# Four opening layer norms moved into the stage ahead, and a changed wait in the last expert stage

## Chip, cores and metric

The program runs on one core of a Trainium2 chip. The metric is the device time of one execution in microseconds (us), the median of several runs. The five engines are TensorE (PE), VectorE (DVE), ScalarE (ACT), GpSimd (POOL) and SyncE (SP), which issues most of the DMAs.

## What is computed

A small vision transformer of four layers with 16 images of 65 tokens each (1040 tokens, 128 features). Every layer is an attention block and an expert block, each with a residual and a layer norm (without scale) in front:

```python
h = tokenizer(x); h = concat([cls, h])
h = h + L0_attn(_layernorm(h)); h = h + L0_ffn(_layernorm(h))
h = h + L1_attn(_layernorm(h)); h = h + L1_ffn(_layernorm(h))
h = h + L2_attn(_layernorm(h)); h = h + L2_ffn(_layernorm(h))
h = h + L3_attn(_layernorm(h)); h = h + L3_ffn(_layernorm(h))
return h
```

L3_attn norms its input a second time. The expert blocks send each token to two experts (L0: four pairs). In L3_ffn an expert's hidden layer is `silu(x @ w1)`, averaged over the expert's tokens; the mean goes through `w2` and is given to the tokens by their gates.

## The kernel before

The kernel is written engine by engine, in a fixed order, with semaphores. There are nine stages: tokenizer, attention 0, experts 0, and so on to experts 3. `h` (named `zT` or, through a shared slot, `hT` in the rows) and its normed copy `core.x` (`xT`) lie transposed, 128 features by 1040 tokens. A stage is one block with a program for each engine. It ends in `Stage.close` (L91 to L94): semaphores are cleared and all engines meet in a barrier. No instruction of a stage starts before the last of the stage ahead has ended; L93 stands for the barrier in the rows.

**The opening layer norm** is the first thing in each stage and runs over three chunks of columns, `CH` = 348, 346 and 346. In `ln_pe` (L162) PE multiplies each chunk of `h` by a centring matrix into banks 0 to 2 (L168), and the squares by a matrix of 1/128 into banks 3 to 5 (L172): three centrings, then three variances. ACT squares (L181) and takes the reciprocal root (L188; L186 for the second root of attention 3). DVE multiplies (L196, in `ln_dve`; in attention 3 L211 to L217, in `ln_twice_dve`). fp32 matmuls have two records each in the profile. Behind the norm ACT loads the function table that the stage needs (Exp or Silu), and at the end of each stage it loads the one of the reciprocal root.

**What follows the norm.** Attention 2 projects queries and keys, 12 matmuls of 346 columns (L1966); DVE (L2195) and ACT (L2114) take them out of the banks. POOL clears the value tile (L1942), DVE then sets its ones (L2265), and only then norms. Attention 3 makes nine products of the twice-normed chunk (L2360), the three `base` ones first; ACT applies silu (L2422), DVE makes `flat` from the whole base (L2437), and PE's swap (L2368) waits for all nine silus. The expert stages 2 and 3 make ten small gate products, one per tile of 104 tokens (L3021, L3181); top-2, places and token lists follow on DVE, with short parts on PE and POOL.

**The stage ends.** Attention 2 and 3 add their output to `h` by the three `CH` chunks (L2260, L2492). Experts 1 and 2 add it by `BLOCKS` of 4, 4 and 2 token tiles, 416, 416 and 208 columns (L2964, L3123). Expert stage 1 ends on PE with two matmuls that only keep the engine busy (L240, called on L2897).

**The tile loop of the last stage** runs over 32 tiles of 128 token places. POOL gathers the rows of a tile (L578, eight buffers), PE turns them (L682), DVE copies the turned tile (L761), PE makes four products with the expert's weights (L690) into bank 2 or 3, ACT applies silu to the bank (L750) into one of two tiles, and DVE sums that tile over its columns (L3271, `sums`), which raises `r.hid_stored`. In `first` of `tiles_pe` the products of a tile wait for

```python
pe.wait_ge(r.hid_stored, (j + 1) * r.parts)
```

With the two credits given at the start, tile j waits for the sum of tile j-2, which had used the same bank. ACT's silu waits for the same sum before it overwrites its tile (L749). SP loads each expert's first weights, 256 KB, eight tiles ahead.

Of the kernel before, what the change touches and what calls it, by code (L numbers as in the profile page):

```python
# [24 lines left out]
ALU = mybir.AluOpType  # L25
# [3 lines left out]
D = 128  # L29
# [162 lines left out]
def ln_dve(core, dve, n, dst):  # L192
    nc = core.nc
    for c, (o, w) in enumerate(CH):
# [5 lines left out]
def ln_twice_dve(core, dve, n, t, once, twice, least=None):  # L200

    nc = core.nc
    for c, (o, w) in enumerate(CH):
# [411 lines left out]

def block_width(b):
    return BLOCKS[b][1] * TW
# [55 lines left out]
def tiles_pe(core, r, pe, begin=None):  # L675
# [8 lines left out]
    def first(p, b):  # L684
# [3 lines left out]
        pe.wait_ge(r.hid_stored, (j + 1) * r.parts)  # L688
# [1178 lines left out]
def stage_attn2(nc, core):  # L1867
# [47 lines left out]
    with nc.Block() as block:  # L1915
# [41 lines left out]
        def _(pe):  # L1957
# [90 lines left out]
            ln_pe(core, pe, n0, core.h, lambda c: None, first=True)  # L2048
# [57 lines left out]
            mix(2)  # L2106

        @block.scalar
        def _(act):
# [46 lines left out]
            ln_act(core, act, n0)  # L2156
            act.preload_act_table(ACT.Exp)
# [29 lines left out]
            act.preload_act_table(RROOT)  # L2187

        @block.vector
        def _(dve):  # L2190
# [75 lines left out]
            ln_dve(core, dve, n0, core.x)  # L2266
# [36 lines left out]
            residual(2)  # L2303
    st.close()
# [7 lines left out]
def stage_attn3(nc, core):  # L2312
# [6 lines left out]
    xn = sb("xn", [D, T])  # L2319
# [27 lines left out]
    with nc.Block() as block:  # L2347
        @block.tensor
        def _(pe):
            pe.wait_ge(core.small_loaded[7], 16)  # L2350
            ln_pe(core, pe, n0, core.h, lambda c: None, first=True)
# [56 lines left out]
            for c, (c0, cw) in enumerate(CH):  # L2408
# [3 lines left out]
                mm.then_inc(out_ready, 1)  # L2412

        @block.scalar
        def _(act):
            ln_act(core, act, n0, core.nothing)
            act.preload_act_table(ACT.Silu)
# [11 lines left out]
            act.preload_act_table(RROOT)  # L2429

        @block.vector
        def _(dve):

            ln_twice_dve(core, dve, n0, t0, core.x, xn, (core.col("a3_g"), EPS ** -1.5))
# [55 lines left out]
            for c, (c0, cw) in enumerate(CH):  # L2490
                dve.wait_ge(out_ready, c + 1)
                nc.vector.scalar_tensor_tensor(core.h[:, c0:c0 + cw], core.bank[5 + c][:, 0:cw], core.col("a3_bo"),  # L2492
                                               core.h[:, c0:c0 + cw], ALU.add, ALU.add).then_inc(h_added, 1)
    st.close()
# [330 lines left out]
def stage_ffn1(nc, core):  # L2825
# [9 lines left out]
        sem, ["steps", "logits_ready", "diff_ready", "ex_ready", "gates_ready", "total_ready", "gates_turned", "gatesT_copied"])  # L2835
    tot_centred, tot_squared, tot_var, tot_rstd = map(sem, ["tot_centred", "tot_squared", "tot_var", "tot_rstd"])
# [5 lines left out]
    with nc.Block() as block:  # L2842
# [12 lines left out]
        def _(pe):  # L2855
# [41 lines left out]
            keep_warm(core, pe, 4, 2)  # L2897

        @block.scalar
        def _(act):  # L2900
# [32 lines left out]
            root(len(BLOCKS) - 1)  # L2933

        @block.vector
        def _(dve):
# [23 lines left out]
            def finish(b):  # L2960
# [4 lines left out]
                                                    core.h[:, block_cols(b)], ALU.mult, ALU.add))  # L2965

# [8 lines left out]
            finish(len(BLOCKS) - 1)  # L2975
    st.close()
# [3 lines left out]
def stage_ffn2(nc, core):  # L2980
# [20 lines left out]
    with nc.Block() as block:  # L3001
# [13 lines left out]
        def _(pe):  # L3015
            tiles_credit_pe(r, pe)
            pe.wait_ge(core.small_loaded[6], 16)
            ln_pe(core, pe, n0, core.h, lambda c: None, first=True)
# [33 lines left out]
            for b in range(len(BLOCKS)):  # L3052
                pairs_add_pe(core, r, cb, pe, b)

        @block.scalar
        def _(act):
            ln_act(core, act, n0)
            act.preload_act_table(ACT.Silu)
# [17 lines left out]
            for b in range(len(BLOCKS)):  # L3076
                pairs_scale_act(core, r, cb, act, lambda v, i: plain.weight[v][:, i:i + 1], b)

        @block.vector
        def _(dve):  # L3080
# [4 lines left out]
            ln_dve(core, dve, n0, core.x)  # L3085
# [34 lines left out]
            for b in range(len(BLOCKS)):  # L3120
# [3 lines left out]
                                        ALU.add).then_inc(h_added, 1)  # L3124
    st.close()
# [3 lines left out]
def stage_ffn3(nc, core):  # L3129
# [23 lines left out]
              "out_ready", "h_added"])  # L3153
    n0 = core.norms
# [3 lines left out]
    with nc.Block() as block:  # L3158
# [11 lines left out]
        def _(pool):  # L3170
            route_hot_pool(core, r, pool)
# [3 lines left out]
        def _(pe):  # L3175
            tiles_credit_pe(r, pe)
            pe.wait_ge(core.small_loaded[8], 16)
            ln_pe(core, pe, n0, core.h, lambda c: None, first=True)
# [17 lines left out]
            tiles_pe(core, r, pe)  # L3196
            pe.wait_ge(silu_ready, r.nt)
# [24 lines left out]
        def _(act):  # L3222
            ln_act(core, act, n0)
            act.preload_act_table(ACT.Exp)
# [11 lines left out]
        def _(dve):  # L3236
# [6 lines left out]
            step(nc.vector.tensor_tensor(share[:, :, 0:E3], expert.unsqueeze(2).broadcast_to([D, E3, E3]),  # L3243
                                         expert.unsqueeze(1).broadcast_to([D, E3, E3]), ALU.is_equal))
            dve.sem_inc(r.hid_stored, 2)
            ln_dve(core, dve, n0, core.x)
# [6 lines left out]
            dve.sem_inc(diff_ready, 1)  # L3253
            route_tiles_dve(core, r, dve, step)
# [12 lines left out]
            def middle(p, b):  # L3267
                j = p * UN + b
                dve.wait_ge(silu_ready, j + 1)
# [198 lines left out]
```

## Time and profile before

| | us |
|---|---|
| median of 3 runs | 773.23 (763.95 to 775.54) |
| the profiled execution, its own time | 778.43 |
| its span, first to last instruction | 776.6 |
| PE busy | 627.8 (81%) |
| ACT busy | 308.3 (40%) |
| DVE busy | 347.7 (45%) |

The span is what the rows below are timed in. Busy time of PE counts pipelined matmuls, so 81% is not 81% of its peak. The granted TensorE clock is given as a share of 2.4 GHz: 1.00 is the full level and 0.50 the lower one, 1.2 GHz.

### The profile page before, as it was taken

What the parts mean: (1) busy time and instruction counts of PE and PEld (TensorE: products, weight loads), DVE (VectorE), ACT (ScalarE), POOL (GpSimd) and SP (SyncE); (2) the same over time, 40 slices, a digit from 0 to 9 for tenths busy, and PEclk for the clock granted to TensorE, in tenths of its full rate; (3) what the DMA queues carried; (4) which work ended last, traced back from release to release, by engine and by line L of the source; (5) the groups of instructions that cost most, each with busy time, mean ns of one, the idle gap of its engine ahead of it and who ended that gap; (6) DMA issues with size and microseconds to landing.
All of it is one profiled execution on the core that took longest, in us unless ns stands there. A gap on an engine that the chain in (4) does not pass through costs nothing. (4 is left out here: it accounts for less than half of the span.)

```text
span 776.6 us, 17334 instructions
## 1 busy us (share of the span) xinstructions
PE 627.8 (81%) x5925; PEld 478.6 (62%) x5925; DVE 347.7 (45%) x904; ACT 308.3 (40%) x742; POOL 273.7 (35%) x292
## 2 busy tenths in 40 slices
PE   9888896399999998789748995977878757964886
PEld 3344553269999995348638983545567643743775
DVE  0157726942222224544461222553554327655663
ACT  0364325226556664452324552533511225231440
POOL 0000001347765677100036770331277720005740
PEclk9998779559999997999957995975889979885998
DMA  8910000249999961000047932000378320055750
GB/s 283 370 38 3 3 2 21 77 177 331 357 373 342 353 229 48 7 2 3 2 146 272 333 112 65 1 2 21 89 233 265 104 72 1 1 227 157 229 173 29
DMA packets 59179, 107.77 MB, mean 139 GB/s; under 512 B 8003, under 2 KB 35556, under 8 KB 58476
## 3 DMA queue, kind: packets, MB, share of 16 engines
q1 hardware_dynamic: 51692, 92.18, 35.5%
q0 software_dynamic: 7424, 14.73, 6.2%
q8 instruction: 41, 0.67, 0.3%
q14 instruction: 22, 0.18, 0.1%
HBM read 91.49 MB, written 15.39 MB: 138 GB/s over the span
## 5 line engine op out<-in xcount | busy, mean ns | idle before, releaser
L690 PE MATMUL banks<-f_xTt,f_w 128*128 128x128 f32 x1152 | 160.9, 285 | 7.6 <-DVE f_sums L3271 7.6
L690 PEld LDWEIGHTS banks<-f_xTt,f_w 128*128 128x128 f32 x1152 | 146.7, 199 | 11.7 <-issue 9.5
L739 ACT ACTIVATE f_hid<-banks,f_w 128x128 f32<-128x128 f32 x352 | 100.7, 369 | 81.3 <-PE banks L690 80.5
L578 POOL DMA_INDIRECT f_rows<-z_rows,f_ids x96 | 91.1, 949 | 58.7 <-PE banks L682 22.6
L699 PE MATMUL banks<-f_w,f_hid 128*128 128x128 f32 x800 | 109.8, 279 | 0.8 <-DVE f_hid L3110 0.8
L699 PEld LDWEIGHTS banks<-f_w,f_hid 128*128 128x128 f32 x800 | 99.2, 194 | 3.3 <-issue 1.6
L770 DVE COPY f_y<-banks 128x128 f32<-128x128 f32 x112 | 32.6, 291 | 145.3 <-PE banks L699 143.8
L435 POOL TENSOR_TENSOR f_tile_hot<-f_tile_hot,token_h 104x240 f16<-104x240 f16 (+1 forms) x6 | 12.5, 2098 | 165.7 <-DVE f_tile_hot L476 165.7
L750 ACT ACTIVATE f_silu<-banks 128x512 f32<-128x512 f32 (+1 forms) x56 | 28.3, 506 | 77.9 <-PE banks L690 77.9
L682 PE MATMUL banks<-small,f_rows 128*128 128x128 f32 x144 | 42.4, 294 | 18.6 <-DMA f_rows<-twice_rows,f_ids 9.3
L761 DVE COPY f_xTt<-banks 128x128 f32<-128x128 f32 x144 | 40.8, 283 | 31.5 <-PE banks L682 30.0
L589 POOL DMA_INDIRECT f_rows<-twice_rows,f_ids x48 | 47.0, 980 | 17.6 <-issue 11.9
L594 POOL DMA_INDIRECT pair_rows<-f_y,f_to_ids x48 | 47.3, 986 | 16.8 <-issue 10.7
L2615 POOL DMA_INDIRECT f_got<-y_rows,f_slot_i x40 | 39.7, 992 | 14.4 <-issue 11.6
L682 PEld LDWEIGHTS banks<-small,f_rows 128*128 128x128 f32 x144 | 21.4, 149 | 24.3 <-DMA f_rows<-twice_rows,f_ids 12.5
L181 ACT ACTIVATE sq<-banks 128x346 f32<-128x346 f32 (+3 forms) x30 | 13.8, 460 | 49.5 <-PE banks L168 48.1
L3271 DVE TENSOR_REDUCE f_sums<-f_silu 128x512 f32 (+1 forms) x32 | 22.0, 688 | 10.8 <-ACT f_silu L750 10.4
L168 PE MATMUL banks<-zT,small 128*128 128x346 f32 (+1 forms) x42 | 18.4, 582 | 7.8 <-PEq L93 7.6
L670 PE MATMUL banks<-small,f_got 104*128 104x104 f32 x40 | 9.8, 417 | 15.0 <-DVE f_got L662 15.0
L172 PE MATMUL banks<-sq,small 128*128 128x346 f32 (+3 forms) x60 | 21.4, 497 | 0.0
L670 PEld LDWEIGHTS banks<-small,f_got 104*128 104x128 f32 x40 | 9.0, 319 | 17.4 <-DVE f_got L662 16.5
L1131 POOL TENSOR_TENSOR a_above_q<-small,a_q_sum 128x512 f32<-128x512 f32 x4 | 4.3, 1074 | 43.7 <-DVE a_q_sum L1409 43.7
(480 smaller groups left out, 1051.6 us busy)
## 6 DMA issues: line engine op xcount, KB each, us to landing
f_w<-in_f_experts SPq DMA_DIRECT2D x88, 514.0 KB, 4.7
f_w<-in_f_experts SPq DMA_DIRECT2D x24, 384.0 KB, 4.0
f_w<-in_f_w SPq DMA_DIRECT2D x32, 256.0 KB, 3.2
y_rows<-zero SPq DMA_DIRECT2D x1, 4096.0 KB, 23.3
y_rows<-f_y SPq DMA_DIRECT2D x64, 64.0 KB
f_down<-in_f_w SPq DMA_DIRECT2D x1, 4096.0 KB
twice_rows<-f_ztok SPq DMA_DIRECT2D x4, 520.0 KB
f_got<-pair_rows SPq DMA_DIRECT2D x8, 208.0 KB
```

Of the source, the lines that this page charges most:

```text
L578: pool.indirect_dma_start(r.rows[j % r.ring][:], None, core.z_rows, bass.IndirectOffsetOnAxis(ap=r.ids[:, j:j + 1], axis=0)).then_inc(r.ro ...
L589: pool.indirect_dma_start(r.rows[j % r.ring][:], None, core.twice_rows, bass.IndirectOffsetOnAxis(ap=r.ids[:, j:j + 1], axis=0)).then_inc( ...
L594: pool.indirect_dma_start(core.pair_rows, bass.IndirectOffsetOnAxis(ap=r.to_ids[:, j:j + 1], axis=0), r.y[j % r.yb][:], None).then_inc(r.y ...
L682: nc.tensor.transpose(core.bank[b % 2][:, 0:SLOTS], r.rows[b % ring][:], core.w("ident")).then_inc(r.turned, 1)
L690: mm = nc.tensor.matmul(core.bank[2 + b % 2][:, m * SLOTS:(m + 1) * SLOTS], r.w[b % UN][:, m * D:(m + 1) * D], r.xT[b % 2][:], start=True, ...
L699: mm = nc.tensor.matmul(core.bank[4 + b % 2][:, 0:D], r.hid[b % 2][:, m, :], r.w[b % UN][:, (up + m) * D:(up + m + 1) * D], start=(m == 0) ...
L739: nc.scalar.activation(r.hid[b % 2][:, m, :], core.bank[2 + b % 2][:, m * SLOTS:(m + 1) * SLOTS], func, bias=r.w[b][:, 2 * r.hm * D + m:2 ...
L750: core.nc.scalar.activation(silu[b % 2][:], core.bank[2 + b % 2][:, 0:n], ACT.Silu).then_inc(silu_ready, 1)
L761: nc.vector.tensor_copy(r.xT[b % 2][:], core.bank[b % 2][:, 0:SLOTS]).then_inc(r.xT_copied, 1)
L770: nc.vector.tensor_copy(r.y[b % r.yb][:], core.bank[4 + b % 2][:, 0:D]).then_inc(r.y_out, 1)
L2615: pool.indirect_dma_start(cb.got[v][i][:], None, r.y_rows, bass.IndirectOffsetOnAxis(ap=r.slot_i[:, at:at + 1], axis=0)).then_inc(got_load ...
L3271: nc.vector.tensor_reduce(sums[:, :, bass.ds(j, 1)].rearrange("p m a -> p (m a)"), silu[b % 2][:].rearrange("p (m s) -> p m s", m=MT), AX, ...
```

## The change

The opening norm of attention 2, experts 2, attention 3 and experts 3 is issued in the stage ahead, behind its last work, and with it the load of the next stage's function table. The order on PE is centre 0, centre 1, variance 0, variance 1, centre 2, variance 2. Chunks are those by which `h` is added: `BLOCK_CH` (416, 416, 208) behind expert stages, `CH` behind attentions. The second normed copy of attention 3 goes to `core.sq2`. The two matmuls on L2897 go. In the last stage PE waits for the silu instead of the sum, and the clearing of two tiles moves from DVE to POOL, with one DVE instruction (L3243) put later.

```diff
+def next_ln_pe(core, pe, n, added, ch):
+    def centre(c):
+        o, w = ch[c]
+        pe.wait_ge(added, c + 1)
+        nc.tensor.matmul(core.bank[c][:, 0:w], core.w("centre"), core.h[:, o:o + w], ...).then_inc(core.ln_centred, 1)
+    def variance(c):
+        pe.wait_ge(core.ln_squared, n + c + 1)
+        nc.tensor.matmul(core.bank[3 + c][:, 0:w], core.w("mean"), core.sq[:, o:o + w], ...).then_inc(core.ln_var, 1)
+    centre(0); centre(1); variance(0); variance(1); centre(2); variance(2)
+def next_ln_act(core, act, n, ch, twice=None):
+    square(0); square(1); root(0); root(1); square(2); root(2)
+BLOCK_CH = [(i * TW, n * TW) for i, n in BLOCKS]
 def first(p, b):                       # in tiles_pe
-        pe.wait_ge(r.hid_stored, (j + 1) * r.parts)
+        if up_read is None:
+            pe.wait_ge(r.hid_stored, (j + 1) * r.parts)
+        else:
+            pe.wait_ge(up_read, j + 1)
 # stage_attn2, stage_ffn2, stage_attn3, stage_ffn3, at the start
-            ln_pe(core, pe, n0, core.h, lambda c: None, first=True)
-            ln_act(core, act, n0)
-            act.preload_act_table(ACT.Exp)         # Silu in ffn2 and attn3
-            ln_dve(core, dve, n0, core.x)          # ln_twice_dve in attn3
 # stage_ffn1, at the end (attn2, ffn2, attn3 alike)
-            keep_warm(core, pe, 4, 2)
+            next_ln_pe(core, pe, core.norms, h_added, BLOCK_CH)
+            next_ln_act(core, act, core.norms, BLOCK_CH)
+            act.preload_act_table(ACT.Exp)
+                dve.sem_inc(h_added, 1)            # in finish(b)
+            ln_dve(core, dve, core.norms, core.x, ch=BLOCK_CH)
 # stage_ffn3
+            nc.gpsimd.memset(share[:], 0.0).then_inc(cleared, 1)
+            nc.gpsimd.memset(gates_wide[:], 0.0).then_inc(cleared, 1)
-            step(nc.vector.memset(gates_wide[:], 0.0))
-            step(nc.vector.memset(share[:], 0.0))
-            step(nc.vector.tensor_tensor(share[:, :, 0:E3], ..., ALU.is_equal))
+            dve.wait_ge(cleared, 2)                # behind diff_ready
+            step(nc.vector.tensor_tensor(share[:, :, 0:E3], ..., ALU.is_equal))
-            tiles_pe(core, r, pe)
+            tiles_pe(core, r, pe, up_read=silu_ready)
+            act.sem_inc(silu_ready, 2)
-                dve.wait_ge(silu_ready, j + 1)
+                dve.wait_ge(silu_ready, j + 3)
```

## Rows read from the trace of the kernel before

**Rows 1.** Timeline, end of attention 3 and start of experts 3: start, us, engine, line
```profile
682.72 2.34 PE L2410 MATMUL banks<-a_vec,small 128*128 128x346 f32 x5
685.10 0.58 DVE L2492 SCALAR_TENSOR_TENSOR zT<-banks,small,zT 128x346 f32<-128x346 f32 x1 [0.98 <-PE banks L2410]
686.73 1.99 PE L168 MATMUL banks<-zT,small 128*128 128x348 f32 x6 [1.67 <-PEq L93]
687.59 1.62 ACT L181 ACTIVATE sq<-banks 128x348 f32<-128x348 f32 x3 [10.78 <-PE banks L168]
688.56 1.91 PE L172 MATMUL banks<-sq,small 128*128 128x348 f32 x6
689.41 1.65 ACT L188 ACTIVATE rstd<-banks,eps 128x348 f32<-128x348 f32 x3 [0.19 <-PE banks L172]
689.99 1.62 DVE L196 TENSOR_TENSOR xT<-banks,rstd 128x348 f32<-128x348 f32 x3 [0.22 <-ACT rstd L188]
690.57 2.01 PE L3181 MATMUL banks<-small,xT 128*104 128x16 f32 x20
```

**Rows 2.** Timeline, end of attention 2 and start of experts 2
```profile
539.72 0.58 DVE L2260 SCALAR_TENSOR_TENSOR zT<-banks,small,zT 128x346 f32<-128x346 f32 x1 [2.00 <-PE banks L2044]
541.48 3.81 PE L168 MATMUL banks<-zT,small 128*128 128x348 f32 x6 [1.79 <-PEq L93]
548.10 2.25 PE L3021 MATMUL banks<-small,xT 128*104 128x8 f32 x20
```

**Rows 3.** Timeline, end of experts 1 and start of attention 2
```profile
486.05 1.88 PE L240 MATMUL banks<-small 128*128 128x512 f32 x4
487.20 0.43 DVE L2964 SCALAR_TENSOR_TENSOR zT<-f_total,small,zT 128x208 f32<-128x208 f32 x1
489.01 1.99 PE L168 MATMUL banks<-zT,small 128*128 128x348 f32 x6 [1.08 <-PEq L93]
491.01 0.35 DVE L2265 MEMSET a_v<- 64x64 f32 x2 [3.37 <-POOL a_v L1942]
492.84 7.26 PE L1966 MATMUL banks<-xT,small 128*128 128x348 f32 x24
```

**Rows 4.** Timeline, end of experts 2 and start of attention 3
```profile
636.18 1.19 PE L670 MATMUL banks<-small,f_got 104*128 104x104 f32 x4 [0.94 <-DVE f_got L662]
647.75 1.54 ACT L2422 ACTIVATE a_base<-banks,small 128x348 f32<-128x348 f32 x3
652.84 1.58 PE L2368 MATMUL banks<-a_flat,small 128*128 128x390 f32 x4 [0.64 <-ACT a_gate L2422]
```

**Rows 5.** Windows: busy us of PE, PEld, DVE, ACT, POOL, then granted clock, DMA
```profile
487.90:489.00 1.10, 0.03 (x1) 0.02 (x1) 0.00 (x0) 0.00 (x0) 0.03 (x1) 1.00 0.00 0
697.40:698.20 0.80, 0.00 (x0) 0.00 (x0) 0.69 (x2) 0.00 (x0) 0.00 (x0) 0.77 0.10 28
541.20:547.20 6.00, 5.72 (x10) 3.53 (x11) 0.47 (x5) 1.93 (x4) 0.00 (x0) 0.50 0.24 70
```

**Rows 6.** Groups by line, 720 to 760: busy us, mean ns | idle before
```profile
L690 PE MATMUL banks<-f_xTt,f_w 128*128 128x128 f32 x228 | 31.6, 283 | 7.6 <-DVE f_sums L3271 7.6
```

**Rows 7.** Timeline of the same loop: gathers and products, first, a pair, last
```profile
709.18 1.01 POOL L578 DMA_INDIRECT f_rows<-z_rows,f_ids  x1 [1.84 <-DVE f_ids L504]
714.18 0.48 PE L682 MATMUL banks<-small,f_rows 128*128 128x128 f32 x1 [1.16 <-DMA f_rows<-z_rows,f_ids]
731.39 1.13 PE L690 MATMUL banks<-f_xTt,f_w 128*128 128x128 f32 x8 [0.53 <-DVE f_sums L3271]
748.01 0.94 POOL L578 DMA_INDIRECT f_rows<-z_rows,f_ids  x1 [0.30 <-PE banks L682]
759.52 1.13 PE L690 MATMUL banks<-f_xTt,f_w 128*128 128x128 f32 x8 [0.57 <-DVE f_sums L3271]
```

**Rows 8.** Timeline of ACT in experts 2, around a table load
```profile
619.70 1.28 ACT L3072 ACT_TABLE_LOAD   x1
621.00 0.31 ACT L3072 ACTIVATE f_plainweight<-f_plainbest 104x10 f32<-104x10 f32 x2
```

More of the change, by code:

```diff
@@ L189, in ln_act, with square, root, ln_dve @@
                              bias=core.eps[:, 0:1]).then_inc(core.ln_rstd, 1)
-def ln_dve(core, dve, n, dst):
+def next_ln_pe(core, pe, n, added, ch):
     nc = core.nc
-    for c, (o, w) in enumerate(CH):
+    def centre(c):
+        o, w = ch[c]
+        pe.wait_ge(added, c + 1)
+        nc.tensor.matmul(core.bank[c][:, 0:w], core.w("centre"), core.h[:, o:o + w],
+                         start=True, stop=True).then_inc(core.ln_centred, 1)
+    def variance(c):
+        o, w = ch[c]
+        pe.wait_ge(core.ln_squared, n + c + 1)
+        nc.tensor.matmul(core.bank[3 + c][:, 0:w], core.w("mean"), core.sq[:, o:o + w],
+                         start=True, stop=True).then_inc(core.ln_var, 1)
+    centre(0)
+    centre(1)
+    variance(0)
+    variance(1)
+    centre(2)
+    variance(2)
+def next_ln_act(core, act, n, ch, twice=None):
+    nc = core.nc
+    def square(c):
+        o, w = ch[c]
+        act.wait_ge(core.ln_centred, n + c + 1)
+        nc.scalar.activation(core.sq[:, o:o + w], core.bank[c][:, 0:w], ACT.Square).then_inc(core.ln_squared, 1)
+    def root(c):
+        o, w = ch[c]
+        act.wait_ge(core.ln_var, n + c + 1)
+        if twice is not None:
+            nc.scalar.activation(core.rstd2[:, o:o + w], core.bank[3 + c][:, 0:w], RROOT,
+                                 bias=twice[:, 0:1]).then_inc(core.ln_rstd2, 1)
+        nc.scalar.activation(core.rstd[:, o:o + w], core.bank[3 + c][:, 0:w], RROOT,
+                             bias=core.eps[:, 0:1]).then_inc(core.ln_rstd, 1)
+    square(0)
+    square(1)
+    root(0)
+    root(1)
+    square(2)
+    root(2)
+def ln_dve(core, dve, n, dst, ch=CH):
+    nc = core.nc
+    for c, (o, w) in enumerate(ch):
         dve.wait_ge(core.ln_rstd, n + c + 1)
@@ L2106, in _ @@
             mix(2)
+            next_ln_pe(core, pe, core.norms, h_added, CH)
         @block.scalar
@@ L2187, in _ @@
             act.preload_act_table(RROOT)
+            next_ln_act(core, act, core.norms, CH)
+            act.preload_act_table(ACT.Silu)
         @block.vector
@@ L2303, in _ @@
             residual(2)
+            ln_dve(core, dve, core.norms, core.x)
     st.close()
@@ L2412, in _ @@
                 mm.then_inc(out_ready, 1)
+            next_ln_pe(core, pe, core.norms, h_added, CH)
         @block.scalar
         def _(act):
-            ln_act(core, act, n0, core.nothing)
-            act.preload_act_table(ACT.Silu)
             for n, (m, c) in enumerate(ups):
@@ L2493, in _ @@
                                                core.h[:, c0:c0 + cw], ALU.add, ALU.add).then_inc(h_added, 1)
+            ln_dve(core, dve, core.norms, core.x)
     st.close()
@@ L2933, in _ @@
             root(len(BLOCKS) - 1)
+            next_ln_act(core, act, core.norms, BLOCK_CH)
+            act.preload_act_table(ACT.Exp)
         @block.vector
@@ L3053, in _ @@
                 pairs_add_pe(core, r, cb, pe, b)
+            next_ln_pe(core, pe, core.norms, h_added, BLOCK_CH)
         @block.scalar
         def _(act):
-            ln_act(core, act, n0)
-            act.preload_act_table(ACT.Silu)
             route_turn_act(core, r, act)
@@ L3077, in _ @@
                 pairs_scale_act(core, r, cb, act, lambda v, i: plain.weight[v][:, i:i + 1], b)
+            next_ln_act(core, act, core.norms, BLOCK_CH, core.nothing)
+            act.preload_act_table(ACT.Silu)
         @block.vector
```

26 lines of the change are left out of this document (11 added, 15 removed).

## Prediction

> **What bounds the kernel now.** I read the page first: no engine is the bound of the whole, the stages follow each other behind barriers, so what counts is how long each stage's own chain is. Then I read the timeline around the four stage starts that change, and there one sees the same picture each time: PE, DVE and ACT take turns on three chunks, and nothing else runs. From the first centring at 686.73 to the end of the gate products at 692.58 pass 5.85 us, at full clock [rows 1]; from the last addition to `h` to the first centring pass 1.05 us (685.68 to 686.73), the barrier. In experts 2 the same work takes 8.87 us (541.48 to 550.35), because PE ran at half its clock [rows 2, 5]. Last I read the groups of the tile loop and the chain of waits: PE's only idle time before its products is 7.6 us in 15 waits for DVE's sums [rows 6], and two tiles take 2.83 us.
>
> **Part 1, the norm behind an attention (experts 3).** All durations are from [rows 1]. The last output product ends at 685.06; PE can take the next matmul about 0.26 before that (an estimate from six records that take 1.99 where their pitch makes 1.74), so centre 0 starts at 684.8, not at 686.73. After it: centre to square 0.86 (686.73 to 687.59), square to variance 0.58 (its 1.62 for three is a pitch of 0.58), variance to root 0.85, root to product 0.58, product 0.52, each matmul 0.58. In the new order: centre 1 685.4, square 0 685.7, variance 0 686.2, variance 1 686.8, centre 2 687.4 (`h` was ready at 685.68, it waits in PE's queue), square 2 688.3, variance 2 688.8, root 2 689.7, its end 690.25, last product 690.3 to 690.8. Behind root 2 ACT loads the next table, 1.28 [rows 8], to 691.5, and then only arrives at the barrier: 692.6. The ten gate products, which before ran half beside the norm of chunk 2, now stand alone, 2.01: 694.6 against 692.58. **+2.0.** The earlier start gives 1.9, and it pays one barrier (1.05), the load (0.7 past DVE's end), the loss of overlap with the products (1.1) and the changed order (1.0). That barrier is no new one; it was paid ahead of the norm, but PE and DVE had nothing to do then that is saved now.
>
> Experts 2 has the same forms, so **+2.0** at equal clock. Four short settings on DVE, hidden beside the norm before, end well before the 2 us of gate products.
>
> **Part 2, attention 2 behind experts 1.** The chunks of 416, 416 and 208 are added one by one and leave DVE at 485.1, 486.7 and 487.63, the last of them in [rows 3]. PE is free at 485.95 (the two L240 matmuls start at 486.05 and go). ACT's queue holds root 2 of the output norm first. Scaling the durations above by width (416 costs 0.70 a matmul, 208 costs 0.35): centre 0 485.95, square 0 486.9, centre 1 486.75, variance 0 487.55, variance 1 488.35, centre 2 489.05, square 2 489.9, variance 2 490.3, root 2 490.9 to 491.4, last product to 491.8, table load to 492.65, barrier (1.08 after L240's end at 487.93) to 493.7. The projections started at 492.84 [rows 3]: +0.9. POOL's clearing of the value tile takes 1.91 from the stage start and DVE's ones 0.35 behind it (to 491.36, with the stage at 488.97), so the first queries now wait until 2.5 us into the stage; with 1.09 for two, PE misses them at its seventh projection by about 0.2. **+1.1.**
>
> **Part 3, attention 3 behind experts 2.** PE ends its additions at 637.37 and DVE at 637.78 [rows 4]. At the half clock of that stretch, centre 0 637.2, centre 1 638.6, variance 0 640.0, variance 1 641.4, centre 2 642.8, variance 2 644.7, two roots each, last root 646.2, table load 647.5, barrier 648.55. The nine products now run one behind another; the base silus start 0.85 later, 649.4 where they started at 647.75, and, 0.58 apart, end at 651.15 instead of 649.29; nine products of 0.58 and a silu bring the swap to 654.6 from 652.84. Both give **+1.8.**
>
> **Clock.** Before, 1.1 us of idle PE left it at full level (1.00 over 487.9 to 489.0), while 3.8 us or more without a matmul (694.4 to 698.2) ended in a fall, 0.77 in 697.4 to 698.2 [rows 5]. The new gaps between the last variance and the next stage's first matmul are 3.1 us in attention 2, 3.5 in attention 3, 3.2 in experts 3: nearer to the second. Once low, PE had to be busy from 541.48 on and was still at 0.50 up to 547.2 [rows 5], 5.7 us in which it does 2.85 us of full-clock work. So a fall costs attention 2 and 3, whose starts are bound by PE, between 0 and 2.85 each, and experts 3 between 0 and 2.0 (its gate products double). I take half of each, 1.45 + 1.45 + 1.0. In experts 2 the low clock was there before; the centrings now come ahead of the fall, or the gate products behind it, and I take -0.4 (bounds -3.0 and +2.0, the norm at full clock and the gate products at half). **+3.5.** The Trainium skill says the same in "TensorE: Matmul & The Clock Gate", "Why this matters for your kernels": idle gaps between bursts of matmuls bring the clock back down. That rule speaks against taking the L240 matmuls out, and the 3.8 us gap agrees.
>
> **Part 4, the tile loop.** A tile's eight records and the turn of a later one have a pitch of 1.07 us where PE does not wait (731.39 to 732.46) [rows 7]. Taking the sum (0.69) out of the wait leaves product, silu and product: 1.13 + 0.1 + 0.60 per two tiles, no bound. DVE needs 0.69 + 0.29 and two starts of 0.05 per tile, 1.08. What is late next is POOL: its gathers go from 709.18 to 748.01 in 31 steps of 1.252 us [rows 7], at its own pace already. The last one lands 3.7 later (the second, issued at 710.49, was awaited until 714.18), at 751.7; turn and copy take 0.8, so the last tile's products start at 752.5 instead of 759.52. **-7.0**, near the 7.6 that PE idles [rows 6]. The DVE instruction put behind `diff_ready` (0.42) stands beside PE's place products (0.55) and costs 0.1; POOL's clearings (1.6 us by DVE's durations) are done 13 us before POOL's first work.
>
> **Sum.** 1.1 + 2.0 + 1.8 + 2.0 = 6.9 at equal clock, +3.5 clock, +0.1, -7.0: **+3.5** on the profiled 778.43, 781.9. The median shown is 5.2 below that execution, which I carry over: **776.5**.
>
> **Rivals.** *A*, the sum above, 773 to 781 with the clock term of attention 2, attention 3 and experts 3 at none or all. *B*, the clock stays up and the barrier does not wait for ACT's table load: the load's excess goes in four places (0.7 to 0.85 each, 3.0), and 6.9 - 3.0 + 0.1 - 7.0 = -3.0, 770. For it: nothing in the trace shows a table load as the last work of a stage. Against it: ACT's next instruction waits for the load (621.00 behind 620.98) [rows 8]. *C*, slower: the clock falls before each of the four starts and costs its bound, 2.85 + 2.85 + 2.0 + 2.0 = 9.7, so +9.7, 783. Its place is the first PE work behind the barrier; it decides as soon as the clock costs anything, as the other terms add up to 0.0. *D*, the loop gains nothing, as its weights (256 KB a tile, in 1.25 instead of 1.41 us) or the gathers land later: +10.5, 783.5. Against it: the page's slices show DMA at 5 to 7 tenths over the loop. *E*, the norms do hide: all 5.85 less 2.01 saved four times, 15.4, and 7.0: 751. The order of part 1 excludes it, as DVE has nothing else beside the norm. *F*, a switch of tables costs more than its load, as the Trainium skill has it.
>
> For *F*: after a load the next ACT instruction starts within 0.02 [rows 8], which bounds it by nothing below; above, one more load's length at each of four barriers, 5.1, 781.6. The Trainium skill ("ScalarE: Activation LUTs", "What ACT_TABLE_LOAD costs") adds a drain of 1.38 us to each switch to another set; by it the sum would be 5.5 more, an estimate. The trace differs at this load.
>
> **Numbers.** A 0.48, B 0.25, C 0.14, D 0.05, E 0.02, F 0.06. The likeliest is A, 776.5. For 8 in 10 the range takes in B and C with the spread between executions (763.95 to 775.54 before): 765 to 786. Two per cent, 15.5 us, is about what a measurement of this kernel can tell: only E, or C and D together, reach it. Faster 0.03, same 0.93, slower 0.04.
>
> **What would show it.** Gate products of experts 3 ending 2 us or more later against the last output product of attention 3 (7.5 before); the table load ahead of the barrier with PE starting 1.05 behind it; the clock at 0.50 behind the starts of attention 2 and 3; gathers still 1.25 apart and 7 us less between the first and last products of the loop. I am wrong if the barrier ends before the load, or if the loop keeps its 1.41 a tile.

## The result, and the profile after

The changed kernel takes 777.03 us (median of 20 executions, 771.09 to 780.85) beside 774.77 for the kernel before (20 executions, 763.95 to 778.71): ratio 1.0069, 95% interval 1.0036 to 1.0102, or 5.3 us slower (2.8 to 7.9) where the runs are set side by side, 2.3 between the medians, well inside the 2% that count as no change. Ratios here and below leave out the executions that lie more than 1.5% above the fastest of the same kernel. The forecast was 776.5 in 765 to 786. In the profile the loop gained what the sum gave it; the moved norms took that back and somewhat more. In the profiled pair (778.43 and 777.1 us, spans 776.6 and 775.3) this can't be seen in the total, since the clock elsewhere differs; so I compare stretches.

Timeline of the changed kernel, end of attention 3 and start of experts 3, the answer to [rows 1]:
```profile
689.85 0.58 DVE L2545 SCALAR_TENSOR_TENSOR zT<-banks,small,zT 128x346 f32<-128x346 f32 x1 [0.77 <-PE banks L2464]
692.22 0.74 PE L199 MATMUL banks<-zT,small 128*128 128x346 f32 x2
693.51 0.85 PE L205 MATMUL banks<-sq,small 128*128 128x346 f32 x2 [0.55 <-ACT sq L222]
694.40 0.55 ACT L230 ACTIVATE rstd<-banks,eps 128x346 f32<-128x346 f32 x1 [0.94 <-PE banks L205]
694.96 1.28 ACT L2484 ACT_TABLE_LOAD   x1
694.98 0.52 DVE L245 TENSOR_TENSOR xT<-banks,rstd 128x346 f32<-128x346 f32 x1 [1.46 <-ACT rstd L230]
696.94 0.52 POOL L3232 MEMSET f_share<- 128x512 f32 x1 [65.60 <-POOLq L93]
697.43 2.27 PE L3243 MATMUL banks<-small,xT 128*104 128x16 f32 x20 [3.07 <-PEq L93]
```
The last addition to `h` starts at 689.85; centre 2, which needs it (done at 690.43), starts only at 692.22, behind two variances in PE's queue. DVE is done at 695.50, the table at 696.24, and the first instruction of the new stage comes 0.70 behind the load. From that addition to the end of the gate products pass 9.85 us; before, 7.48. The addition stands 4.75 later in this trace than before; with that taken off, centre 2 starts at 687.47, variance 2 at 688.76, root 2 at 689.65, the load ends at 691.49 and the first gate product starts at 692.68, where part 1 had 687.4, 688.8, 689.7, 691.5 and 692.6.

Windows of the changed kernel, with the columns of [rows 5]: attention 2's first projections, experts 2's gate products, the end of experts 2 and the start of attention 3, experts 3's gate products and what follows.
```profile
490.00:491.00 1.00, 0.00 (x0) 0.00 (x0) 0.38 (x1) 1.00 (x1) 0.00 (x0) 0.87 0.00 0
491.00:497.00 6.00, 4.49 (x8) 2.82 (x9) 1.29 (x4) 0.84 (x2) 1.91 (x1) 0.50 0.00 0
549.00:554.00 5.00, 4.75 (x27) 4.76 (x28) 1.38 (x9) 0.18 (x1) 0.00 (x0) 0.50 0.27 85
651.70:654.00 2.30, 2.27 (x4) 1.50 (x5) 0.00 (x0) 0.55 (x1) 0.00 (x0) 0.50 0.00 0
696.00:698.00 2.00, 0.57 (x7) 0.60 (x7) 0.32 (x3) 0.24 (x1) 1.06 (x2) 1.00 0.34 98
698.00:700.00 2.00, 2.00 (x19) 1.99 (x19) 0.26 (x1) 0.00 (x0) 0.56 (x1) 0.74 0.94 328
```
PE works at 1.2 GHz (0.50) just behind three of the four barriers, and falls to it during experts 3's products.

Groups of the tile loop after, and its first and last gather (timeline), the answers to [rows 6, 7]:
```profile
L745 PE MATMUL banks<-f_xTt,f_w 128*128 128x128 f32 x238 | 33.9, 291 | 0.0
L627 POOL DMA_INDIRECT f_rows<-z_rows,f_ids x32 | 30.3, 947 | 11.3 <-issue 8.5 <-DVE f_ids L553 1.8 <-PE banks L734 0.9
L734 PE MATMUL banks<-small,f_rows 128*128 128x128 f32 x31 | 9.9, 320 | 1.6 <-DMA f_rows<-z_rows,f_ids 1.3
```
```profile
716.54 1.02 POOL L627 DMA_INDIRECT f_rows<-z_rows,f_ids  x1 [1.84 <-DVE f_ids L553]
755.36 0.94 POOL L627 DMA_INDIRECT f_rows<-z_rows,f_ids  x1 [0.30 <-issue]
761.97 0.30 PE L3262 MATMUL banks<-small,f_sums 128*128 128x128 f32 x1 [1.57 <-ACT f_silu L805]
```
The 7.6 us of idle before the products are gone, the gathers are 1.252 us apart as before, and PE finishes 6.6 us behind the last of them instead of 14.2. First gather to the turning of the sums: 45.43 us, before 53.04.

Stretches between two fixed instructions, which can be read in every profiled kernel (us, before and after):

- **Attention 2's start** (last output-norm variance to first values product): 14.43, 17.88.
- **Experts 2's start** (last output product to end of gate products): 11.52, 12.19.
- **Experts 2's middle** (end of gate products to last addition to `h`): 87.06, 89.27.
- **Attention 3's start** (last addition to `h` to first rotary swap): 15.43, 17.14.
- **Experts 3's start** (as in the first fence): 7.48, 9.85.
- **Routing of experts 3**, POOL's clearings at its head among it: 16.60, 16.84.
- **Loop**: 53.04, 45.43.

The norms cost 3.45 + 0.67 + 1.71 + 2.37 + 0.24 = 8.4 at the four starts and in the routing, and 2.21 in experts 2's middle, 10.6 together; the loop gives 7.6.

The middle of experts 2 is easily missed, since no instruction of it was changed. Its placing products (L400, in the changed kernel L449) wait in PE's queue behind eight products of 416 columns for the shared expert, and these ran at full clock before and mostly at half in the changed kernel. Windows from the first of the eight to the first placing product, before, after, and in e9 (experiment 7):
```profile
552.36:555.22 2.86, 2.86 (x8) 1.50 (x9) 2.14 (x8) 1.53 (x3) 0.00 (x0) 1.00 0.55 124
555.67:560.19 4.52, 4.52 (x9) 2.30 (x10) 1.44 (x5) 1.53 (x3) 0.00 (x0) 0.63 0.66 163
541.91:547.59 5.68, 5.68 (x9) 2.65 (x10) 2.14 (x8) 1.54 (x3) 0.00 (x0) 0.50 0.67 173
```
The first placing product starts 4.88 behind the end of the gate products before and 7.34 after. In all eight traces with moved norms it is 7.25 to 8.33, in five of the six without them 4.87 or 4.88, and 6.57 in the sixth (e11). The whole middle takes 88.53 to 90.25 with moved norms and 85.90 to 87.34 without.

### The profile page after: what moved, and what is told of

Its sections match the earlier page's. It is cut to its first block and busy times, and to the rows that moved or that the text cites. A ratio compares the mean times of both kernels' runs of the same rounds, so it can differ in the third digit from the quotient of the medians.

```text
span 775.3 us, 17322 instructions
## 1 busy us (share of the span) xinstructions
PE 628.6 (81%) x5921; PEld 480.7 (62%) x5921; DVE 345.7 (45%) x902; ACT 308.1 (40%) x742; POOL 274.7 (35%) x294
## 5 line engine op out<-in xcount | busy, mean ns | idle before, releaser
L722 PE MATMUL banks<-small,f_got 104*128 104x104 f32 x40 | 9.8, 417 | 13.7 <-DVE f_got L714 13.7
L465 PE MATMUL banks<-f_tile_hot,f_in_hot 104*128 104x64 f16 (+2 forms) x100 | 5.4, 206 | 14.9 <-POOL f_tile_hot L484 13.2
L1445 DVE TENSOR_SCALAR a_kx<-banks,small 128x512 f32<-128x512 f32 x16 | 11.2, 746 | 12.0 <-PE banks L1206 12.0
```

## The experiments

Ratios are to runs of the kernel before on the same chip. Experiments 1 to 3, 4 to 6, and 7 and 8 are three comparisons, each with its own runs of the kernel before; a difference across two of them is one of ratios, and its interval combines both. A "dummy" is a 512-column matmul whose result nobody reads, made by the helper that the kernel already had, here called `keep_warm(core, pe, bank, n)`; one takes 0.86 us at full clock. Dummies compute nothing of the output and change nothing in it.

**1. The loop alone** (e1) and **the norms alone** (e2).
```diff
 # e1: kernel before, in the last experts stage
-            tiles_pe(core, r, pe)
-            pe.wait_ge(silu_ready, r.nt)
+            tiles_pe(core, r, pe, up_read=silu_ready)
+            pe.wait_ge(silu_ready, r.nt + 2)
 # e2: the changed kernel with these lines as before
```


> The kernel before with the changed wait of the last tile loop alone; all nine opening norms stay where they were. My theory (the wait gives 7 to 7.6, the moved norms cost about that): 766 to 769 where the kernel before has 774 to 775, ratio 0.990. From the first gather to the turn of the sums 45.4 us, as in the changed kernel, against 53.0 before. Rival (the wait gives its 7 only because the norm and its settings left DVE and POOL): 50 to 53 us there and a ratio near 1.00.

> The changed kernel with the old wait in the last tile loop; all four norms in the stage ahead. My theory: slower than before by 8 (7 to 11), ratio 1.011, about 783; loop 53 us from first gather to the turn of the sums. Rival (the norms are neutral, and the 0.7% is a cost of the new wait in other places): ratio 1.000 to 1.003 and a loop unlike either.

Measured: e1 768.63, ratio 0.9941 (0.9904 to 0.9977), 4.6 us less (1.8 to 7.4). e2 788.72, ratio 1.0179 (1.0129 to 1.0229), 13.9 more (10.0 to 17.7). e1's time lies in the 766 to 769 expected, but its gain is smaller than the 7 to 7.6 behind it, with 7 still inside the interval. In its trace the loop takes 45.71. e2 missed: the price has the right sign but 10.4 was predicted, and in its trace the boundary stretches read 18.35, 12.20, 17.45 and 11.23, or 10.4 above the kernel before's. Another 2.2 are in experts 2's middle (89.23). The changed kernel set beside e1 is a second reading of the norms alone, as both have the new wait: 9.9 more (6.1 to 13.7).

**2. The loads behind the barrier** (e3). All four switches are made at the head of the next stage, where ACT waits anyway.
```diff
             next_ln_act(core, act, core.norms, BLOCK_CH)
-            act.preload_act_table(ACT.Exp)
 # ... and in attention 2's ACT block, ahead of its first work
+            act.preload_act_table(ACT.Exp)
```


> The changed kernel, with the four loads of the next stage's function table taken behind the barrier, to the start of the stage. My theory (the barrier waits for ACT's load): the first PE work of each stage comes 0.7 to 0.85 us earlier, 3.0 in all, of which attention 3 loses up to 0.4 again as its first silu waits for the load: 774.5 if the changed kernel has 777, ratio to it 0.997. Rival (the barrier takes its 1.2 us from DVE's last product, whatever ACT does): first PE work within 0.1 of the changed kernel's distance, attention 3 slower by 0.4, ratio 1.000.

Measured: 776.19, ratio 1.0027 (0.9989 to 1.0066), 3.3 below the changed kernel's ratio, with an interval of 0.7 above to 7.2 below. The stretches between the two kernels are sharper: last variance to first projection 7.36 instead of 8.22, last output product to gate products 7.86 instead of 8.59, last addition to first product of attention 3 9.01 instead of 9.61, and 6.86 instead of 7.58 in experts 3. **Each load held its barrier by 0.6 to 0.86,** 2.9 in all, as expected. Timeline of e3 at attention 2's start:
```profile
488.53 0.38 DVE L245 TENSOR_TENSOR xT<-banks,rstd 128x208 f32<-128x208 f32 x1 [0.79 <-ACT rstd L230]
489.96 1.28 ACT L2211 ACT_TABLE_LOAD   x1 [1.47 <-PEq L93]
490.16 2.47 PE L2021 MATMUL banks<-xT,small 128*128 128x348 f32 x4 [2.13 <-PEq L93]
```
DVE's last product is now the last to arrive (488.91), and PE starts 1.25 behind it while the load runs. But the gate products of experts 3 ran at half clock there (3.62 instead of 2.27), which gave the gain of that stage back and more.

**3. Dummies behind the moved norms** (e4): three behind each last variance.
```diff
             next_ln_pe(core, pe, core.norms, h_added, CH)
+            keep_warm(core, pe, 7, 3)
```


> The changed kernel with three matmuls of 512 columns on PE behind the last variance of each of the four moved norms, into a bank that nobody reads. They compute nothing. My theory (the idle gap ahead of the stages brings the clock down, to the cost of 2.4 us in attention 2, 1.6 in experts 2, 1.4 in attention 3, 0.3 in experts 3): granted clock 1.00 over the gaps and the first 3 us of the stages, 5 us less in all, 772, ratio to the changed kernel 0.993. Rival (the clock falls all the same, or the matmuls at half clock hold the barrier up by 1 to 2 us each): ratio 1.000 to 1.008.

Measured: 771.77, ratio 0.9976 (0.9936 to 1.0015), 7.2 below the changed kernel (3.2 to 11.2). Timeline of e4 at attention 2's start, and its windows there:
```profile
489.27 2.74 PE L289 MATMUL banks<-small 128*128 128x512 f32 x6
493.27 1.99 PE L2021 MATMUL banks<-xT,small 128*128 128x348 f32 x6 [1.26 <-PEq L93]
```
```profile
490.00:493.00 3.00, 2.01 (x5) 0.57 (x3) 0.31 (x1) 1.21 (x1) 0.00 (x0) 1.00 0.00 0
493.00:497.00 4.00, 3.73 (x13) 2.53 (x14) 1.76 (x5) 1.10 (x2) 2.29 (x2) 1.00 0.00 0
```
The dummies delay the first projection by 0.84, yet the values come 7.16 behind it instead of 9.66: **the fall of the clock cost attention 2 2.5 us.** That is also all there was between 7.19 (before) and 9.66: POOL's clearing in front of the first queries costs nothing. In attention 3, first product to swap fell from 7.53 to 6.12; the gate products of experts 2 from 3.60 to 2.12, those of experts 3 from 2.27 to 1.98. The time is what was expected, but not its account: with the delay by the dummies taken in, the four starts are 2.8 shorter together, attention 3 from its first swap to its last addition another 1.6 (30.59 to 28.98), and the rest of the 7.2 is not in them.

**4. The old order** (e5): centre 0, 1, 2, then variance 0, 1, 2, and ACT alike.
```diff
-    variance(0)
-    variance(1)
     centre(2)
+    variance(0)
+    variance(1)
     variance(2)
```


> The changed kernel with one edit: in the four moved norms TensorE takes centre 0, 1, 2 and then variance 0, 1, 2, and ScalarE square 0, 1, 2 and then root 0, 1, 2, as the kernel before did. My sum put 1.0 us of each stage's cost down to the order centre 0, 1, variance 0, 1, centre 2. Theory: behind attention 2 and 3 the last variance comes about 0.9 earlier, and so does the next stage's start; the two other places are held by the last chunk of h and gain 0 to 0.3. Sum -2.0 on the changed kernel's 777.0: 775 (ratio to before 1.000 to 1.004). Rival: centre 2 is held by h in every place, as root 1 would be held by it then; 0 or slower by up to 1, 777 to 778.

Measured: 781.51, ratio 1.0071 (1.0030 to 1.0111), outside the 1.000 to 1.004 expected: nothing of the 2.0 can be seen in the time, with an interval of 4 either way around the changed kernel's. The trace shows the step and where it went. Timeline of e5 at the start of experts 3, and a window of its gate products:
```profile
685.77 0.58 DVE L2545 SCALAR_TENSOR_TENSOR zT<-banks,small,zT 128x346 f32<-128x346 f32 x1 [0.92 <-PE banks L2464]
687.32 1.91 PE L205 MATMUL banks<-sq,small 128*128 128x348 f32 x6
689.84 1.28 ACT L2484 ACT_TABLE_LOAD   x1
692.30 1.89 PE L3243 MATMUL banks<-small,xT 128*104 128x16 f32 x10 [3.07 <-PEq L93]
```
```profile
692.00:696.00 4.00, 3.69 (x22) 3.72 (x23) 0.36 (x4) 0.00 (x0) 1.44 (x2) 0.50 0.87 311
```
The first gate product comes 6.53 behind the last addition instead of 7.58, and 7.54 instead of 8.59 in experts 2: the order cost 1.05 at either, as the sum had it, against a second expectation of 0.9. But the products then take 3.62 at half clock. Attention 2 got 0.58 and, in this trace, kept its clock (7.17 to the values); attention 3 got nothing, since there DVE's last of three operations a chunk is late, not the last root.

**5. Loads behind the barrier and one dummy each** (e6).

> The changed kernel with both remedies: the four table loads behind the barrier and one 512-column matmul of no use behind each moved norm's last variance. Theory that the moved norms cost a load's excess and a fall of the clock at each boundary: the next stage's first matmul comes 7.4 us behind the last output-norm variance as with the loads moved alone (8.2 in the changed kernel), the values of attention 2 follow its projections by 7.2 at full clock instead of 9.7, the gate products take 2.0 instead of 3.6 in experts 2 and 2.0 to 2.3 in experts 3. About -1.6 for the loads and -6 for the clock on 777.0: 770. Rival: the time without the load makes the dummy matmuls bind and one of them is too few to hold the clock: 774 to 776, as with the loads moved alone.

Measured: 775.09, ratio 0.9959 (0.9922 to 0.9995), 8.5 below the changed kernel (4.7 to 12.3), so 768.5 on its scale. The first projection is 7.36 behind the variance and the values 7.16 behind that, as expected; the gate products take 2.89 and 2.44, so one dummy holds the clock in part. The 770 of the theory fits better than the 774 to 776 of the rival, though the rival's reason, too few dummies, shows in the gate products.

**6. Dummies in three gaps of the old layout** (e7), on top of e1, and **in attention 2** (e8).
```diff
 # e7: experts 1, behind the products that open the combination
+            keep_warm(core, pe, 4, 6)
 # experts 2, behind the shared expert's last products
+            keep_warm(core, pe, 7, 4)
 # attention 2, behind mix(2)
+            keep_warm(core, pe, 7, 1)
 # e8: also in attention 2's turn(n), whose wait for the exponentials is put behind the other wait and the dummy
-                pe.wait_ge(exp_done, n + 1)
                 if n >= 2:
                     pe.wait_ge(expT_set, n - 1)
+                    keep_warm(core, pe, T_BANK[n % 2], 1)
+                pe.wait_ge(exp_done, n + 1)
```


> The kernel before with the changed wait of the last loop, and matmuls of no use (512 columns each) in three idle stretches of TensorE: six in experts 1 where it waits 6.4 us for the first rows of the combination, four in experts 2 where it waits 4.3 us for the same, one behind attention 2's last output product. No norm is moved. Theory that a low clock, and not the barrier or the order, is what the norms at the head of experts 2 and attention 3 pay: first centring to last logits of experts 2 takes 5.9 at full clock (7.3 with the loop's wait alone), attention 3's start 1.5 to 2 less, experts 1's output norm 1 to 2 less: 4 to 6 below the 768.6 of the loop's wait alone, so 763 to 765, ratio to before 0.985 to 0.988. Rival: these stretches are bound by the rows' loads and by DVE and ScalarE, so the clock gives back under 1.5: 767 to 769.

> The kernel of the loop's wait with the matmuls in three gaps, and one more 512-column matmul of no use ahead of the turning of the exponentials of each pair of images from the third on in attention 2 (six of them). The records show TensorE at half clock there for 25 us (513 to 538) with 18 us of matmuls in it. Theory: the clock stays up, and the stretch from the projections to the last output product takes 32 to 34 instead of 38.8: 5 to 7 less, 757 to 760. Rival: the six take 0.9 each out of a TensorE that is already busy 0.8 of the time at half clock, without lifting it: 3 to 5 slower, 767 to 770.

Measured: e7 764.73, ratio 0.9873 (0.9821 to 0.9925), 5.3 below e1 (0.4 to 10.2): the size was expected, the places weren't. Its span is e1's (760.0 and 760.7), and the named stretches got no shorter: experts 2's start 12.53 against 9.91 (the dummy behind attention 2's last product ran at half clock, 1.91, as did the norm behind it), attention 3's 15.28 against 14.79. Where its median gains I can't say. e8 760.73, ratio 0.9817 (0.9776 to 0.9859). Windows of attention 2 in the kernel before, then in e8:
```profile
513.00:538.00 25.00, 19.42 (x233) 13.32 (x230) 11.56 (x27) 8.00 (x19) 4.75 (x5) 0.52 0.01 1
```
```profile
512.00:517.00 5.00, 5.00 (x88) 3.27 (x89) 2.75 (x5) 0.66 (x2) 1.04 (x1) 0.66 0.02 3
517.00:530.00 13.00, 10.86 (x127) 6.50 (x125) 6.23 (x17) 6.64 (x14) 2.09 (x2) 1.00 0.01 1
```
First values to last output product takes 35.46 instead of 38.93 in e7, and experts 2 begins at full clock, 8.70 instead of 12.53: 7.3 us in the trace, 4.3 in the ratios (0.8 above to 9.5 below), where 5 to 7 and a stretch of 32 to 34 were expected. e8, which has the dummies of e7 too, is the fastest kernel of the study. Its edit also swaps two waits; what that does alone was not run.

**7. The same base again, and the norms moved on it** (e8b, e9, e10). e10 is the changed kernel with the dummies of experts 1 and 2 and of attention 2, and nothing else (the base, e8b, has one more, behind attention 2's last product); e9 has besides the loads behind the barrier, the old order and one dummy behind each moved norm.

> The kernel with the loop's wait, the matmuls in three gaps and those in attention 2, once more, as the base of the three beside it: 0.9817 of before in the last comparison, so 0.978 to 0.986 again.

> The changed kernel with everything that the runs so far point to: loads behind the barrier, centre and variance in the old order, one 512-column matmul of no use behind each moved norm, and the matmuls in the gaps of experts 1 and 2 and in attention 2. The norms are moved, and their three added costs (load's excess, order, clock) taken out. My sum of 6.9 at equal clock less what the traces showed for the loads (0.85, 0.73, 0.4, 0.7) and the order (0.6, 1.05, 0, 1.05) leaves 1.5 for the move itself: ratio to the base beside it 1.000 to 1.004, 761 to 764. Rival, that a norm moved ahead of the barrier hides part of itself: 2 to 4 below the base. Rival, that the barrier behind the norm and the products in a row cost more than the sum says: 4 to 7 above it.

> The changed kernel with the matmuls of no use in the gaps of experts 1 and 2 and in attention 2 alone, so that it stands to the base beside it as the four moved norms do, and nothing else. Theory: the moved norms cost 6.9 at equal clock and what the fall of the clock at the boundaries takes, 3.5 in my sum: 8 to 13 above the base, 769 to 774 (moved alone on the kernel before they cost 14, between 10 and 18). Rival: the 14 was made of phases of the clock elsewhere, and on a base whose clock is held the cost is that of the boundary stretches read from the trace, 8.4 less attention 2's 2.5: 5 to 7 above.

Measured: e8b 761.21, ratio 0.9821 (0.9779 to 0.9863); e9 763.88, 0.9854 (0.9807 to 0.9901), 2.6 above the base (2.3 below to 7.5 above); e10 774.64, 0.9993 (0.9964 to 1.0022), **13.3 above the base (9.4 to 17.3)**. e9 hit the time that was expected. e10 lies just above its 8 to 13 and refutes its rival of 5 to 7. The four starts, in the order of the list above, then experts 2's middle and the loop:

- e8b: 14.44, 8.85, 15.68, 7.47, middle 86.32, loop 47.38
- e10: 16.89, 12.20, 17.40, 11.20, middle 88.74, loop 48.71
- e9: 14.11, 8.87, 18.53, 7.79, middle 88.53, loop 46.66

Windows of e10 at the heads of attention 2, experts 2 and experts 3:
```profile
485.00:489.00 4.00, 3.76 (x8) 2.40 (x9) 1.29 (x4) 0.25 (x1) 1.91 (x1) 0.60 0.00 0
540.00:544.00 4.00, 3.91 (x23) 3.94 (x24) 0.52 (x4) 0.00 (x0) 0.00 (x0) 0.50 0.36 102
688.00:692.00 4.00, 3.99 (x23) 3.99 (x24) 0.46 (x4) 0.00 (x0) 1.15 (x2) 0.50 1.04 393
```
e10's four starts are 11.25 above the base's, experts 2's middle 2.4, and the middle of attention 2 (37.62 against 34.25) another 3.4. With its load, its order and part of its clock mended, e9 matches the base at three starts (-0.33, 0.02, 0.32) and loses 2.85 at attention 3's, 2.6 of it ahead of the first product, where PE still idles for 3.95. It loses 2.2 more in experts 2's middle: there the clock is not mended, as the window of e9 above shows. Timeline of e9:
```profile
634.18 1.02 PE L289 MATMUL banks<-small 128*128 128x512 f32 x2
637.56 0.36 DVE L266 TENSOR_TENSOR xT<-banks,rstd 128x208 f32<-128x208 f32 x1
639.16 1.25 PE L2416 MATMUL banks<-sq,small 128*128 128x348 f32 x3 [3.95 <-PEq L93]
```
PE is done at 635.20, DVE at 637.92 and the barrier at 639.16, where before the first attention products began as soon as chunk 0 was normalised.

**8. Dummies ahead of the tile loops** (e11), on the same base.
```diff
+            keep_warm(core, pe, 5, 5)
             for v in range(r.v):
                 route_hot_pe(core, r, pe, v)
```


> The base beside it with five more 512-column matmuls of no use in the idle stretch ahead of the placing of tiles in experts 1 and experts 3 (5.5 and 6.2 us idle there), so that the tile loops start at full clock. In the records their first 5 us of matmuls run at half. Theory that the loop of experts 1 and 3 is paced by its gathers: nothing or up to 2 less, 757 to 760. Rival that TensorE's work at the head of the loops counts in full: 4 to 6 less, 754 to 757.

Measured: 761.68, ratio 0.9833 (0.9793 to 0.9874), 0.9 above the base within 4.5 either way. Its mean granted clock was higher (0.9005 over its timed runs, against 0.8925), and its 31 steps from first to last gather in experts 3 took 38.79, as in all the others (38.78 to 38.85).

The experiment did not bring about what it was to test. Windows of e11 around the dummies and the first products of the last loop, and of its base over the same part of the loop:
```profile
692.60:699.60 7.00, 5.13 (x30) 2.14 (x28) 4.99 (x12) 0.00 (x0) 5.20 (x3) 0.97 0.61 183
699.60:706.60 7.00, 5.74 (x27) 5.13 (x28) 1.85 (x7) 1.84 (x4) 5.17 (x7) 0.51 0.54 165
697.60:704.60 7.00, 5.52 (x26) 4.91 (x27) 1.69 (x6) 1.84 (x4) 5.17 (x7) 0.50 0.59 187
```
The dummies lifted the clock for 7 us (0.97), and it was back at half before the first products of the tiles, as in the base; in experts 1 likewise (0.50 from 407 on, 4 us behind the first gather). So no run here has a loop that starts at full clock. **What the traces do show is that the gathers of the last loop keep their pace of 1.252 us whatever PE's clock, and with the new wait the sums are turned 6.6 to 9.9 us behind the last of them;** the longest of these is e10, with PE at 0.74 in the 6.5 us behind the last gather.

## Why the prediction was right, and where a size was off

**Rival A held:** the mechanism named, the path through the barrier, the clock behind it and the loop's next pace are what the runs show. That 776.5 and 777.03 lie 0.5 apart is luck, as single places were off by up to 2.6 and made up for each other. (The forecast's own terms give 776.7: 778.43 + 3.5 - 5.2.) In the profile, the norms cost, with each place's clock term taken in:

| | forecast | changed against before | changed against e1 |
|---|---|---|---|
| attention 2's start | 1.1 + 1.45 | 3.45 | 3.45 |
| experts 2's start | 2.0 - 0.4 | 0.67 | 2.28 |
| experts 2's middle | 0 | 2.21 | 2.57 |
| attention 3's start | 1.8 + 1.45 | 1.71 | 2.35 |
| experts 3's start and routing | 2.0 + 1.0 + 0.1 | 2.61 | 2.61 |
| all | 10.5 | 10.6 | 13.3 |

The two columns of readings differ by the clock at the old norms: over the old norms of experts 2 and attention 3 it was 0.53 and 0.66 in the profiled execution of the kernel before, and 0.72 and 0.73 in e1's. The terms, as predicted and as read:

- *Part 1, +2.0 at equal clock.* The start in experts 3 moved from 5.47 to 7.58 behind the last addition, and with the products at full clock (2.0) that is +2.1. In experts 2: 8.59 + 2.0 against e8b's 8.85, both at full clock, +1.7. The pieces were right too: the load 0.72, the order 1.05.
- *Part 2, +0.9 and +0.2.* +0.98 for the first projection; the 0.2 for POOL's clearing was 0 (7.16 to 7.17 at full clock, 7.19 before).
- *Part 3, +1.8.* The stretch came out 1.71 longer, and with the first products at half clock (the fourth window of the changed kernel, 0.50). At full clock it would be less still: the 1.4 that e4 took off first product to swap is clock, not layout. So the 1.8 was too high for the layout alone.
- *Clock, +3.5: the mis-sized term.* I took half of each bound. Attention 2 paid 2.5 (1.45 taken), attention 3 1.4 (1.45 taken), experts 3 0.3 in this trace but 1.6 in those of e2, e3, e5 and e10 (1.0 taken). In experts 2 the gate products paid 1.6, the eight products behind them and what waits for these 2.2 to 2.5 (the middle, for which the sum had no term), and the norm, now at full clock, gave 2.7 back, a gain that exists only where the old norm stood at half clock, as in [rows 2]; with the base's clock held up (e8b) there was none to give. In the changed kernel's trace that makes 2.5 + 1.1 + 1.4 + 0.3 = 5.3 where the sum had 3.5; experts 2 is the place that it had wrong, -0.4 for 1.1 or more. A second reading agrees. Over 24 timed runs of the kernel before in the comparison of e1 to e4, time falls by 0.52 us for each 0.001 of mean granted clock (correlation -0.79; over all 29, 0.59 and -0.85). e2's mean is 0.0114 under theirs, worth 5.9 by that slope, and e10's is 0.0117 under e8b's, worth 6.1. That leaves 8.0 and 7.2 for the equal-clock part, for which the sum had 6.9. It is a regression over runs, so it shows that clock and time go together, not which stretch pays.
- *The loop, -7.0.* -7.6 in the trace (53.04 to 45.43) by the mechanism named: no wait for the sums, gathers 1.252 apart. In the time it is -4.6 alone (e1), and -8.5 (3.9 to 13.2) as the changed kernel against e2. The +0.1 for what was queued was 0.24.

So the sum had 10.5 for the norms and -7.0 for the loop, where the runs have 9.9, 13.9 and 13.3 for the norms and -4.6 to -8.5 for the loop: +5.3 (2.8 to 7.9) in all instead of +3.5, which lies inside that interval. The stretches account for 10.6 to 13.3 of the norms' price, so nothing that is clear of the noise is left over; a second low phase in the middle of attention 2 (3.4 us in e10) may come on top, which one profiled execution of each kernel can't prove. The forecast was also tied to a median of before of 773.23, which became 774.77 with more runs and hardly changes what was forecast, +3.3.

**The others.** *B* fails: the barrier does wait for the load (e3) and the clock does fall (e4). *C* was nearly the mechanism: the clock fell behind three barriers of four in the profiled run, and its terms for the four starts, 2.85 + 2.85 + 2.0 + 2.0, are above the largest that were read there, 2.5, 1.4, 1.6 and 1.6, together 7.1. With the 2.5 in experts 2's middle, for which it had no term, its 9.7 is nearly reached; against that stand the 2.7 that the norm in experts 2 gave back, and the time is 6 below its 783. *D* fails by the loop's trace. *E* fails: even with the load, the order and most of the clock at the starts mended (e9) nothing is hidden, for the reason given, that PE, DVE and ACT take turns in either place and have nothing else to do there. *F* fails here: the next stage's first instruction came 0.70 behind the load's end, while it came 1.05 behind DVE's last product where no load stood (e3, 488.91 to 489.96); ahead of it, the load starts at 694.96, where the last root ends at 694.95. So no 1.38 us stands on either side of it. The Trainium skill's figure of a drain ("ScalarE: Activation LUTs", "What ACT_TABLE_LOAD costs") is not borne out here. The Trainium skill's rule in "TensorE: Matmul & The Clock Gate" ("Why this matters for your kernels"), that gaps between bursts bring the clock down, was one that counted, and e4 agrees with 2.5 us in attention 2. It is not the whole account, as the last section shows.

## What to carry to other kernels

Before you move work ahead of a barrier, ask whether another engine has work to set beside it there. Here the same three engines take turns in both places, and the move pays the overlap that it had with the next stage, and the barrier then waits for the slowest tail, a table load included. Read each stage with the granted clock beside it, and not its start alone: four to five tenths of the price here were TensorE at half clock behind the barriers, 2.2 us of it in a stretch of experts 2 that nobody had edited. A few matmuls of no use where TensorE waits anyway took 8 us off (761 against 769 with the loop's wait alone), but not everywhere: ahead of the tile loops the clock fell again before it was needed. When a loop's wait is taken away, look at once for the next pace, here gathers 1.252 us apart on POOL.

## What the runs showed of the hardware that I had not expected

The clock also falls where TensorE had hardly idled. Windows of the kernel before, in its first attention stage:
```profile
60.00:73.00 13.00, 10.63 (x223) 5.18 (x225) 9.85 (x17) 6.05 (x9) 1.07 (x1) 1.00 0.01 2
73.00:80.00 7.00, 6.91 (x97) 3.85 (x93) 4.88 (x10) 1.60 (x2) 1.07 (x1) 0.51 0.01 4
80.00:88.00 8.00, 7.08 (x285) 4.56 (x283) 5.94 (x10) 4.36 (x6) 0.00 (x0) 1.00 0.02 4
```
PE was busy 10.63 of 13 us at full level, fell to half for 7 us in which it was busy throughout, and rose again. Such phases stand elsewhere too (35 to 39 here and 57 to 61 in e4, both at 0.58 with PE busy throughout), and a kernel's executions differ by 10 us or more with no change in its program. The stage of attention 0 is the same program in all 14 profiled kernels and took 80.9 to 88.4 us, barrier to barrier. The two ends of that range, e10 and e1, with the granted clock at 0.94 and 0.83:
```profile
35.84:116.73 80.89, 69.05 (x1312) 40.13 (x1312) 45.83 (x81) 37.23 (x58) 5.61 (x11) 0.94 0.08 25
36.38:124.81 88.43, 77.63 (x1312) 45.07 (x1312) 46.04 (x81) 37.23 (x58) 5.60 (x11) 0.83 0.07 20
```
What starts such a phase no run here shows. It means that single profiled executions can't be subtracted from one another as wholes. That is why 2 us of order (e5) show in the trace and not in the time.
